# Moments that wait for a quarter of the residual, and a mask added in 64x64 tiles

## The chip, the cores and the metric

The kernel runs on one core of one Trainium2 chip. The metric is device time in microseconds (us) of a whole execution, the median of the runs shown; lower is better. One further execution was profiled, and all rows below are from it.

## The reference

A decoder of two layers on x of shape 8 x 256 x 256 (batch, sequence, model). Each layer adds three things to the residual, each computed from its layer norm:

```
x = x + L0_attn(ln(x))             # retention
x = x + L0_xattn(ln(x), ctx, mask) # cross attention, masked: x0
x = x + L0_ffn(ln(x))              # experts, top 1 of 8, hidden 1024: e0
x = x + L1_attn(ln(x))             # causal self-attention: a1
x = x + L1_xattn(ln(x), ctx)       # cross attention, no mask: x1
x = x + L1_ffn(ln(x))              # experts, top 2 of 8, hidden 704: e1
```

The masked cross attention has 16 heads of 16. With q, k and v projected from ln(x) and ctx:

```
scores = einsum('bhqd,bhkd->bhqk', q, k) / sqrt(16)
scores = where(mask[None, None], -1e9, scores)
attn   = softmax(scores, axis=-1)
ctx    = einsum('bhqk,bhkd->bhqd', attn, v)
```

and a projection of ctx with a bias follows. The mask has the same shape for all batches and heads, 256 x 256.

## The kernel before

The six stages run one after another, each in a block of its own: the five engines get their instructions in the order in which the code of the stage writes them, wait for each other on semaphores, and meet in a barrier between two blocks. The residual x stays in SBUF, 128 partitions by 16 tiles of 256 columns, two tiles a batch.

**Cross layer** (`cross_layer`, from line 1270). The work goes in head pairs, 8 a batch, 64 in all. Steps s run over batches and k over the pairs; in one step TensorE (loops at the end of `tensor`) does `scores_T` of batch s, `scores` of batch s + 1, and spread over the pairs `values`, the projections of later batches (line 80 to 82 in the profile) and the turning and output projection of batch s - 1. Two sets of scores are made. `scores` (L1833) gives queries x keys in the tile x_S, from which VectorE takes the row maxima with the mask added (`maximum`, L1577, four instructions and their readouts a pair). The maxima are turned, stored and loaded as two more rows of Qs. `scores_T` (L1812) gives keys x queries in x_T, two PSUM banks, one for each head of the pair (kk), as four f32 matmuls of 50 rows: kk = 0 in the rows 0 to 63 of the array and kk = 1 in the rows 64 to 127. In the masked layer the turned mask (masknegT, 128 partitions by 512 bf16 values, 0 or -1e30) is added in the same banks by a matmul with the identity for each bank (L1817):

```
for kk in range(2):
    last = pe.matmul(T2[:, kk * BANK:(kk + 1) * BANK], ident_bf[:, :], flat(masknegT[:, :, :]),
                     start=False, stop=True, skip_group_check=True)
last.then_inc(s_T, 1)
```

ScalarE then takes the exponential of both banks in one instruction (`exponent`, L1688) into x_PT. The next `scores_T` waits for it, since there is one x_T; in the same way the next `scores` waits for the maxima, since there is one x_S. `values` (L1852) multiplies x_PT by V in 32-column tiles. SyncE issues the stores and loads that regroup K and Q (k_store, k_load, q_store, q_load, m_store, m_load) in the order of its loop over s, which starts at -3.

**The seam from e0 to a1.** The experts of e0 add their rows into a DRAM copy of the residual, y_rows. At the end of the block SyncE waits for the last of these additions (L830), issues four loads of 512 KB, one for each four tiles (two batches) of x (L833), waits for all four (L837) and enters the barrier. The block of `self_layer` (from line 1988) has no code for SyncE. Its VectorE begins with `ln_stats(0)` (L2153, L2158), the rotary tables (L2136 to L2143), `ln_out(0)` (L2165), and the low parts of three weights (L2129, L2132), then the turned tables (L2147, L2148); ScalarE begins with the high parts of the weights (L2242); TensorE turns the tables and then h (L2322). The weights of a1 are loaded in e0.

`expert_layer` is also the last stage (e1); there it writes the output and reloads nothing.

Of the kernel before, what the change touches and what calls it, by code (L numbers as in the profile page):

```python
# [602 lines left out]
def expert_layer(nc, name, x, consts, w, top, hidden, next_loads, out=None):  # L603
# [21 lines left out]
    with ExitStack() as ctx:  # L625
# [158 lines left out]
        def _(sp):  # L784
# [46 lines left out]
            if out is None:  # L831
                for q in range(4):
                    sp.dma_start(x[:, q * 4:(q + 1) * 4, :],  # L833
                                 y_rows[q * 4 * P:(q + 1) * 4 * P, :].rearrange("(t p) n -> p t n", p=P))\
                      .then_inc(s_got[q], 16)
                for q in range(4):
                    sp.wait_ge(s_got[q], 16)  # L837
            else:
# [225 lines left out]
        def _(dve):  # L1064
# [186 lines left out]
            y_copy(GROUPS - 1)  # L1251


def cross_raws(nc, ctx, name, w, masked):
# [22 lines left out]
def cross_layer(nc, name, x, consts, w, raws, masked):  # L1277
# [15 lines left out]
    with ExitStack() as ctx:  # L1293
# [33 lines left out]
        if masked:  # L1327
            mask_f = sb("mask_f", [P, TT, SEQ])
            allmasked = sb("allmasked", [P, TT])
            anykey = sb("anykey", [P, TT])  # L1330
            anykey_b = sb("anykey_b", [P, TT, P])
            anykey_r = sb("anykey_r", [P, SEQ])
            masked_f = sb("masked_f", [P, TT, SEQ])
            maskneg = sb("maskneg", [P, TT, SEQ])
            summed = sb("summed", [P, 2, TT, SEQ])
            masknegT = sb("masknegT", [P, TT, SEQ], BF16)

        k_rows = nc.dram_tensor(f"{name}_k_rows", (DT, 2, HD, PAIRS, SEQ), F32).ap()
# [48 lines left out]
        def _(sp):  # L1387
# [51 lines left out]
            for n in range(3):  # L1439
                for kk in range(2):  # L1440
                    sp.dma_start(Ks[n][64 * kk + KQ:64 * kk + KM, :, :].bitcast(F32), ones[:, :, :].bitcast(F32))\
                      .then_inc(s_ones, 16)
            for s in range(-3, BATCH):
                if real(s + 2):
                    k_load(s + 2)
# [326 lines left out]
        def _(pe):  # L1772
# [28 lines left out]
            def scores_T(b, p):  # L1801
# [13 lines left out]
                if masked:  # L1815
                    for kk in range(2):
                        last = pe.matmul(T2[:, kk * BANK:(kk + 1) * BANK], ident_bf[:, :], flat(masknegT[:, :, :]),  # L1817
                                         start=False, stop=True, skip_group_check=True)
                last.then_inc(s_T, 1)
# [167 lines left out]

def self_layer(nc, name, x, consts, w, raws):

# [16 lines left out]
    with ExitStack() as ctx:  # L2006
# [116 lines left out]
        def _(dve):  # L2123
# [26 lines left out]

            def ln_stats(b):
                for t in range(TT):
                    dve.bn_stats(stats[:, t, :], x[:, 2 * b + t, :]).then_inc(s_stats, 1)  # L2153
# [283 lines left out]
def build(nc, t, out):  # L2437
    Scope.taken.clear()
    with ExitStack() as ctx:
# [37 lines left out]
        with ExitStack() as kept:  # L2477
            a1_raws, a1_loads = self_raws(nc, kept, "a1", a1)
            Scope.clear_semaphores(nc)
            expert_layer(nc, "e0", x, consts, e0, top=1, hidden=1024, next_loads=a1_loads + x1_loads)  # L2480
            self_layer(nc, "a1", x, consts, a1, a1_raws)
        cross_layer(nc, "x1", x, consts, x1, x1_raws, masked=False)
# [75 lines left out]
```

## Time and profile before

| what | value |
|---|---|
| median of 3 runs | 1847.13 us (1846.45 to 1847.49) |
| the profiled execution | 1849.68 us |
| its span, first to last instruction | 1847.8 us |
| TensorE matmul busy | 1576.9 us, 85% |
| TensorE weight load busy | 1323.6 us, 72% |
| VectorE busy | 1248.8 us, 68% |
| ScalarE busy | 935.2 us, 51% |
| GpSimd busy | 608.2 us, 33% |
| mean granted TensorE clock | 0.928 |
| HBM, mean over the span | 104 GB/s |
| x0's exponentials start | 287.67 to 471.00 us |
| last VectorE instruction of e0, first of a1 | 794.83, 811.71 us |

The shares are means over stages with different limits, so they don't tell what either place is worth; times such as 794.83 are us from the start of the span. The busy time of TensorE counts each matmul with its latency, and overlapping ones once.

### The profile page before, as it was taken

Reading aid. Unit: us, or ns where it says so; the run is one execution under the profiler, and the core shown is the slowest. Engines: PE = TensorE matmul, PEld = TensorE weight load, DVE = VectorE, ACT = ScalarE, POOL = GpSimd, SP = SyncE. Lnnn points to the kernel's source line nnn. Section 1 sums busy time; section 2 is a strip of 40 time slices with the busy share of each in tenths; the row PEclk is TensorE's granted clock in tenths of the full one; section 3 lists DMA queues with packets and bytes.
Section 4 is the critical chain, followed back from the end, with each engine's and each line's share of the span. In section 5 each row is a group of like instructions: output and inputs, shape, how many; then the busy total and the mean of one; then the engine's idle time right before and its main releaser. Section 6 shows DMA issues by size and latency. Waiting matters only on the chain. (4 is left out here: it accounts for less than half of the span.)

```text
span 1847.8 us, 37605 instructions
## 1 busy us (share of the span) xinstructions
PE 1576.9 (85%) x13744; PEld 1323.6 (72%) x13744; DVE 1248.8 (68%) x3317; ACT 935.2 (51%) x2256; POOL 608.2 (33%) x812
## 2 busy tenths in 40 slices
PE   4989659998669999937999999967888659999996
PEld 3777545664369999936777778745665349999996
DVE  3899566776479989835555555444766478888885
ACT  2222125554347777724555555542665336666663
POOL 1233132230113223215655665531221113334342
PEclk9999768999879999969999999995999869999998
DMA  4000055551457787830000000006662236667664
GB/s 142 1 1 0 1 124 127 120 112 24 135 188 201 218 228 207 261 84 1 2 1 1 1 2 1 1 20 151 139 135 61 96 110 203 196 185 211 189 199 98
DMA packets 123579, 193.07 MB, mean 104 GB/s; under 512 B 14617, under 2 KB 97241, under 8 KB 120281
## 3 DMA queue, kind: packets, MB, share of 16 engines
q1 hardware_dynamic: 108816, 170.89, 31.3%
q0 software_dynamic: 14592, 19.93, 6.1%
q8 instruction: 104, 1.70, 0.4%
q14 instruction: 67, 0.54, 0.1%
HBM read 154.94 MB, written 37.75 MB: 104 GB/s over the span
## 5 line engine op out<-in xcount | busy, mean ns | idle before, releaser
L976 PE MATMUL e_U<-e_XT_lo,e_WU_hi 128*128 128x256 f32 (+1 forms) x1032 | 298.7, 289 | 2.9 <-DVE e_XT_lo L1205 2.9
L977 PE MATMUL e_U<-e_XT_hi,e_WU_hi 128*128 128x256 f32 (+1 forms) x1032 | 292.7, 284 | 0.0
L978 PE MATMUL e_U<-e_XT_hi,e_WU_lo 128*128 128x256 f32 (+1 forms) x1032 | 292.4, 283 | 0.0
L863 POOL DMA_INDIRECT e_y<-e_YS,e_to_u x76 | 121.3, 1596 | 378.2 <-DVE e_YS L1215 185.3
L976 PEld LDWEIGHTS e_U<-e_XT_lo,e_WU_hi 128*128 128x128 f32 (+1 forms) x1032 | 192.9, 187 | 6.6 <-DVE e_XT_lo L1205 3.6
L977 PEld LDWEIGHTS e_U<-e_XT_hi,e_WU_hi 128*128 128x128 f32 (+1 forms) x1032 | 192.9, 187 | 0.0
L978 PEld LDWEIGHTS e_U<-e_XT_hi,e_WU_lo 128*128 128x128 f32 (+1 forms) x1032 | 192.8, 187 | 0.0
L1197 DVE TENSOR_TENSOR e_WU_lo<-e_WU,e_WU_hi 128x512 fp32r<-128x512 f32 (+1 forms) x258 | 172.2, 668 | 14.5
L2254 ACT ACTIVATE a_PR<-a_S,a_negmax 128x128 f32<-128x128 f32 (+1 forms) x256 | 105.8, 425 | 138.1 <-DVE a_negmax L2186 107.6
L1688 ACT ACTIVATE x_PT<-x_T 128x1024 f32<-128x1024 f32 x128 | 130.8, 1022 | 74.7 <-PE x_T L1817 49.2
L1029 ACT ACTIVATE e_WU_hi<-e_WU 128x512 fp32r<-128x512 f32 (+1 forms) x258 | 155.5, 603 | 0.0
L994 PE MATMUL e_Y<-e_WD_hi,e_H_lo 128*128 128x256 f32 x516 | 147.9, 287 | 1.0 <-DVE e_H_lo L1245 1.0
L995 PE MATMUL e_Y<-e_WD_hi,e_H_hi 128*128 128x256 f32 x516 | 145.8, 283 | 0.0
L996 PE MATMUL e_Y<-e_WD_lo,e_H_hi 128*128 128x256 f32 x516 | 144.7, 280 | 0.0
L2102 POOL TENSOR_TENSOR a_PR<-a_PR,a_rinv 128x128 f32<-128x128 f32 (+1 forms) x256 | 122.7, 506 | 61.9 <-DVE a_rinv L2190 61.9
L1577 DVE CUSTOM_DVE_ANT_0 x_summed<-x_S,x_maskneg 128x256 f32<-128x256 f32 x256 | 93.2, 420 | 40.4 <-PE x_S L1833 39.6
L2185 DVE TENSOR_REDUCE a_negmax<-a_S 128x1 f32<-128x128 f32 x128 | 35.9, 280 | 124.1 <-PE a_S L2366 124.1
L1245 DVE TENSOR_TENSOR e_H_lo<-e_HT,e_H_hi 128x256 fp32r<-128x256 f32 (+1 forms) x258 | 107.4, 416 | 2.9 <-ACT e_H_hi L1059 2.9
L1200 DVE TENSOR_TENSOR e_WD_lo<-e_WD,e_WD_hi 128x256 fp32r<-128x256 f32 (+1 forms) x258 | 107.6, 417 | 0.0
L1059 ACT ACTIVATE e_H_hi<-e_HT 128x256 fp32r<-128x256 f32 (+1 forms) x258 | 105.1, 407 | 3.4 <-DVE e_HT L1241 1.7
L1030 ACT ACTIVATE e_WD_hi<-e_WD 128x256 fp32r<-128x256 f32 (+1 forms) x258 | 104.8, 406 | 0.0
L1054 ACT ACTIVATE e_HT<-e_U 128x256 f32<-128x256 f32 x138 | 52.7, 382 | 101.1 <-PE e_U L978 101.1
(380 smaller groups left out, 4496.2 us busy)
## 6 DMA issues: line engine op xcount, KB each, us to landing
e_WU<-in_L_ffn_w SPq DMA_DIRECT2D x30, 1024.0 KB, 8.2
e_WU<-in_L_ffn_up_proj SPq DMA_DIRECT2D x23, 704.0 KB, 4.3
e_WU<-in_L_ffn_gate_proj SPq DMA_DIRECT2D x23, 704.0 KB, 5.7
e_WD<-in_L_ffn_w SPq DMA_DIRECT2D x15, 1024.0 KB, 12.8
e_WD<-in_L_ffn_down_proj SPq DMA_DIRECT2D x23, 640.0 KB, 7.6
x_k_rows<-x_K SPq DMA_DIRECT2D x16, 512.0 KB, 2.9
x_Ks<-x_k_rows SPq DMA_DIRECT2D x32, 256.0 KB, 4.3
x_q_rows<-x_Q SPq DMA_DIRECT2D x16, 512.0 KB, 2.9
```

What stands on the lines that cost most here:

```text
L863: pool.indirect_dma_start(out=y_rows, out_offset=where, in_=YS[n][:, t, :], in_offset=None, compute_op=ALU.add).then_inc(s_ys[n], 16)
L976: pe.matmul(o, hi, XT_lo[n][:, kk, :], start=(kk == 0), stop=False)
L977: pe.matmul(o, hi, XT_hi[n][:, kk, :], start=False, stop=False)
L978: last = pe.matmul(o, lo, XT_hi[n][:, kk, :], start=False, stop=(kk == DT - 1))
L994: pe.matmul(o, lo, WD_hi[0:size, m, :], start=(m == 0 and t == 0), stop=False, skip_group_check=True)
L995: pe.matmul(o, hi, WD_hi[0:size, m, :], start=False, stop=False, skip_group_check=True)
L996: last = pe.matmul(o, hi, WD_lo[0:size, m, :], start=False, stop=(m == NM - 1), skip_group_check=True)
L1029: act.activation(WU_hi[:, :, c:c + size], WU[n][:, :, c:c + size], ACT.Copy).then_inc(s_wuh, 1)
L1197: dve.tensor_tensor(WU_lo[:, :, c:c + size], WU[n][:, :, c:c + size], WU_hi[:, :, c:c + size], ALU.subtract).then_inc(s_wul, 1)
L1200: dve.tensor_tensor(WD_lo[0:size, m, :], WD[n][0:size, m, :], WD_hi[0:size, m, :], ALU.subtract).then_inc(s_wdl, 1)
L1688: act.activation(PT[n % RING][:, :, :, :].rearrange("p k t s -> p (k t s)"), T2[:, :], ACT.Exp, scale=SC)\
L2102: pool.tensor_tensor(p_, p_, rinv[:, n % RS, t:t + 1].broadcast_to([P, P * (t + 1)]), ALU.mult)\
```

## The change

Three edits. (1) SyncE no longer waits for the four reloads; their four semaphores are returned by `expert_layer`, handed to `self_layer`, and VectorE waits for one of them ahead of the moments of every even batch. (2) SyncE makes a copy of the turned mask in which the two halves of the partitions are exchanged. (3) The mask of each bank is added by two matmuls of 64 rows by 64 columns instead of one of 128 by 128: bank 0 from masknegT, bank 1 from the copy. The four of a pair use the four quarters of the array.

```diff
@@ expert_layer, sync
                     sp.dma_start(x[:, q * 4:(q + 1) * 4, :],
                                  y_rows[q * 4 * P:(q + 1) * 4 * P, :].rearrange("(t p) n -> p t n", p=P))\
                       .then_inc(s_got[q], 16)
-                for q in range(4):
-                    sp.wait_ge(s_got[q], 16)
...
+    return s_got
@@ cross_layer
             masknegT = sb("masknegT", [P, TT, SEQ], BF16)
+            masknegT_swapped = sb("masknegT_swapped", [P, TT, SEQ], BF16)
+            s_swapped = sem("mask_T_swapped")
@@ cross_layer, sync
             for s in range(-3, BATCH):
+                if s == -1 and masked:
+                    sp.wait_ge(s_maskn, 2)
+                    for h in range(2):
+                        sp.dma_start(masknegT_swapped[64 * (1 - h):64 * (2 - h), :, :], masknegT[64 * h:64 * (h + 1), :, :])\
+                          .then_inc(s_swapped, 16)
                 if real(s + 2):
                     k_load(s + 2)
@@ cross_layer, tensor, scores_T
                 if masked:
-                    for kk in range(2):
-                        last = pe.matmul(T2[:, kk * BANK:(kk + 1) * BANK], ident_bf[:, :], flat(masknegT[:, :, :]),
-                                         start=False, stop=True, skip_group_check=True)
+                    if n == 0:
+                        pe.wait_ge(s_swapped, 32)
+                    for kk, turned in enumerate((masknegT, masknegT_swapped)):
+                        for h in range(2):
+                            r = 64 * (h if kk == 0 else 1 - h)
+                            last = pe.matmul(T2[64 * h:64 * (h + 1), kk * BANK:(kk + 1) * BANK], ident_bf[r:r + 64, r:r + 64],
+                                             flat(turned[r:r + 64, :, :]), start=False, stop=True, skip_group_check=True)
                 last.then_inc(s_T, 1)
@@ self_layer, vector
             def ln_stats(b):
+                if b % 2 == 0:
+                    dve.wait_ge(x_ready[b // 2], 16)
                 for t in range(TT):
@@ build
-            expert_layer(nc, "e0", x, consts, e0, top=1, hidden=1024, next_loads=a1_loads + x1_loads)
-            self_layer(nc, "a1", x, consts, a1, a1_raws)
+            x_ready = expert_layer(nc, "e0", x, consts, e0, top=1, hidden=1024, next_loads=a1_loads + x1_loads)
+            self_layer(nc, "a1", x, consts, a1, a1_raws, x_ready)
```

TensorE at the first two pairs of the masked layer, before (the names in brackets are semaphores; x0_exp is raised by the exponential, x0_max by the maxima):

```order
L1817 MATMUL x_T<-x_masknegT,ident_bf 128x512 x2
L1833 MATMUL x_S<-x_Ks,x_Qs 128x256 [waits x0_max,x0_q_stacked,x0_k_stacked]
L1833 MATMUL x_S<-x_Ks,x_Qs 128x256 x3
L1861 MATMUL x_FB<-ident,x_NM 8x128 [waits x0_q_f,x0_max]
L1861 MATMUL x_FB<-ident,x_NM 8x128
L1812 MATMUL x_T<-x_Qs,x_Ks 128x256 [waits x0_exp]
L1812 MATMUL x_T<-x_Qs,x_Ks 128x256 x3
L1817 MATMUL x_T<-x_masknegT,ident_bf 128x512 x2
```

and in the change:

```order
L1828 MATMUL x_T<-x_masknegT,ident_bf 64x512 [waits x0_mask_T_swapped]
L1828 MATMUL x_T<-x_masknegT,ident_bf 64x512
L1828 MATMUL x_T<-x_masknegT_swapped,ident_bf 64x512 x2
L1844 MATMUL x_S<-x_Ks,x_Qs 128x256 [waits x0_max,x0_q_stacked,x0_k_stacked]
L1844 MATMUL x_S<-x_Ks,x_Qs 128x256 x3
L1872 MATMUL x_FB<-ident,x_NM 8x128 [waits x0_q_f,x0_max]
L1872 MATMUL x_FB<-ident,x_NM 8x128
L1819 MATMUL x_T<-x_Qs,x_Ks 128x256 [waits x0_exp]
L1819 MATMUL x_T<-x_Qs,x_Ks 128x256 x3
L1828 MATMUL x_T<-x_masknegT,ident_bf 64x512 x2
L1828 MATMUL x_T<-x_masknegT_swapped,ident_bf 64x512 x2
```

The order of the groups is the same; each pair has four mask matmuls for two, and the first waits once for the copy. SyncE, in the change, in the start-up of the masked layer:

```order
L1412 DMA x_k_rows<-x_K 128x4x256 [waits x0_k_stacked,x0_k_lo]
L1449 DMA x_masknegT_swapped<-x_masknegT 64x512 [waits x0_maskneg]
L1449 DMA x_masknegT_swapped<-x_masknegT 64x512
L1421 DMA x_Ks<-x_k_rows 16x2048 [waits x0_k_stored]
L1422 DMA x_Ks<-x_k_rows 32x2048
```

The two copies stand between the store of K of batch 1 and its load, and are the only rows added there.

## Rows read from the trace of the kernel before

**Rows 1.** Windows, one batch of x0: window, length, busy us of engines, clock, DMA share, GB/s.
```profile
319.99:344.94 24.95, 24.56 (x214) 15.22 (x212) 17.95 (x82) 14.10 (x20) 6.09 (x8) 1.00 0.61 134
```

**Rows 2.** Timeline of x0, one pair: start us, us, engine, line, operation, count, idle before.
```profile
360.94 0.50 PE L1812 MATMUL x_T<-x_Qs,x_Ks 50*128 50x256 f32 x4
361.37 0.61 PE L1817 MATMUL x_T<-x_masknegT,ident_bf 128*128 128x512 bf16 x2
361.90 0.50 PE L1833 MATMUL x_S<-x_Ks,x_Qs 48*128 48x256 f32 x4
362.01 1.03 ACT L1688 ACTIVATE x_PT<-x_T 128x1024 f32<-128x1024 f32 x1 [0.75 <-PE x_T L1817]
...
363.96 0.50 PE L1812 MATMUL x_T<-x_Qs,x_Ks 50*128 50x256 f32 x4
```

**Rows 3.** Timeline of x0, a pair in which x_T waits for the exponential.
```profile
369.19 0.51 PE L1812 MATMUL x_T<-x_Qs,x_Ks 50*128 50x256 f32 x4 [0.19 <-ACT x_PT L1688]
```

**Rows 4.** Timeline of TensorE, windows so narrow that few matmuls are merged.
```profile
360.94 0.38 PE L1812 MATMUL x_T<-x_Qs,x_Ks 50*128 50x256 f32 x2
...
361.16 0.28 PE L1812 MATMUL x_T<-x_Qs,x_Ks 50*128 50x256 f32 x2
...
361.60 0.38 PE L1817 MATMUL x_T<-x_masknegT,ident_bf 128*128 128x512 bf16 x1
...
365.36 0.42 PE L1852 MATMUL x_O<-x_PT,x_V 128*32 128x256 f32 x4
```

**Rows 5.** One line's instructions (L1852), four batches: min/median/max ns of one.
```profile
L1852 PE MATMUL x_O<-x_PT,x_V x256: 379/379/403, 320.7 to 415.9; 128*32 128x256 f32 x128
```

**Rows 6.** Timeline of x0, VectorE ahead of an x_S.
```profile
367.06 0.26 DVE L1613 RECIPROCAL x_rinv<-x_BB 128x16 f32<-128x16 f32 x1
...
369.99 0.08 DVE L1577 DVE_READ_ACCUMULATOR2_ANT x_NM<- 128x1 f32 x1
...
370.17 0.50 PE L1833 MATMUL x_S<-x_Ks,x_Qs 48*128 48x256 f32 x4
```

**Rows 7.** Timeline of x1 (no mask): one pair, and two exponentials a batch apart.
```profile
1406.04 0.50 PE L1812 MATMUL x_T<-x_Qs,x_Ks 50*128 50x256 f32 x4
1406.38 0.40 PE L1833 MATMUL x_S<-x_Ks,x_Qs 48*128 48x256 f32 x4
...
1331.51 1.02 ACT L1688 ACTIVATE x_PT<-x_T 128x1024 f32<-128x1024 f32 x1
...
1353.96 1.02 ACT L1688 ACTIVATE x_PT<-x_T 128x1024 f32<-128x1024 f32 x1
```

**Rows 8.** The seam from e0 to a1: timeline, SyncE's waits, the reload's landing.
```profile
801.74 2.02 SPq L833 DMA_DIRECT2D x<-e_y  x4
811.69 2.06 ACT L2242 ACTIVATE a_wq_hi<-a_raw_wq 128x2048 fp32r<-128x2048 f32 x1 [18.38 <-PEq L625]
811.71 0.75 DVE L2153 BATCH_NORM_STATS2 a_stats<-x 128x6 f32<-128x256 f32 x2 [16.19 <-PEq L625]
...
SPq L837 <- DMA x<-e_y: 7.4, 2, 6.1
...
DMA to landing us min/median/max: 3.9/6.1/7.9
```

**Rows 9.** The start of a1: timeline, and a window (busy us, clock).
```profile
814.54 2.35 DVE L2129 SCALAR_TENSOR_TENSOR a_wq_lo<-a_raw_wq,a_wq_hi 128x1024 fp32r<-128x1024 f32 x2
...
822.35 1.11 PE L2322 MATMUL a_FB<-ident,a_h 128*128 128x128 f32 x4 [7.21 <-DVE a_sinT L2148]
...
822.35:830.20 7.85, 6.28 (x22) 5.42 (x23) 1.98 (x3) 0.60 (x1) 0.86 (x2) 0.50 0.00 0
```

**Rows 10.** Start-up of x0: the turned mask, and SyncE's waits in x0.
```profile
248.34 0.68 DVE L1539 TENSOR_SCALAR x_masknegT<-x_BB 128x512 bf16<-128x512 f32 x1
...
SPq L1419 <- DMA x_k_rows<-x_K: 14.9, 8, 6.0
```

More of the change, by code:

```diff
@@ L1985, in self_raws, with self_layer @@
     return raws, loads
-def self_layer(nc, name, x, consts, w, raws):
+def self_layer(nc, name, x, consts, w, raws, x_ready):
     HD = 64
```

## The prediction

> **What bounds the kernel now.** The change touches two places, so I read two stretches, not the shares of the whole page. The first is the masked cross layer (x0), where the mask matmuls are; the second is the seam between the first expert layer (e0) and self-attention (a1), where SyncE waits for the residual.
>
> For x0 I took the busy time per batch of eight head pairs [rows 1]: 24.95 us a batch, TensorE busy 24.56 of it at the full clock, VectorE 17.95, ScalarE 14.10. So TensorE sets the pace. The reader should see in the timeline [rows 2] how it works through one pair: four x_T matmuls at 360.94, two mask matmuls at 361.37, four x_S at 361.90, with the exponential starting at 362.01 and ending at 363.04, long before TensorE comes back to x_T (the next is at 363.96). That is a margin of about 0.9 us, and most of the pairs have one like it. Two pairs a batch have none: there x_T waits for the exponential [rows 3]. There the chain mask, exponential, next x_T sets the time, and the mask is in that chain too.
>
> The seam: SyncE issues the four reloads from 801.74 to 803.76, waits 7.4 us in all, and the first instructions of a1 start at 811.69 and 811.71 [rows 8]. Landing takes 3.9 us at the shortest and 7.9 at the longest. The longest fits the last quarter: landed at 811.2, where SyncE's 7.4 us of waiting end, it was issued at 803.3, the start of the last of the four issues. The shortest must then be the first one, issued into an empty queue at 801.74: 805.6. From 811.71 VectorE works almost without a gap until 822.3, and TensorE's first real work, turning h at 822.35, waits for VectorE's last table [rows 9]. Nothing else is running, so every microsecond by which VectorE starts earlier should arrive at the end of the kernel.
>
> **Part 1, the wait for the reload.** Removed: SyncE's waits for four quarters. Added: VectorE waits for the quarter of a batch before the moments of batches 0, 2, 4 and 6. The barrier now only waits for SyncE to have issued. From the last landing to the first instruction of a1 it took 811.2 to 811.7, 0.5 us, so it can be over at 803.8 + 0.5 = 804.3, ahead of the landing of quarter 0 at 805.6. VectorE, stopped there, starts at 805.7 and not 811.7: **6.0 us less**. Queued behind that wait are the tables, the normalised h and the low parts of the weights, all needed by TensorE; they slide by the same 6.0. ScalarE starts 7.4 us earlier with the high parts, and that brings no more: its first high part is done at 813.75 and VectorE needs it at 814.54, so it already was early [rows 9]. The waits for quarters 1 to 3 cost nothing: the last lands at 811.2, and the moments of batch 2 come a whole batch and more after those of batch 0. The bounds: 7.4 less if the start could follow the barrier (quarter 0 landing as early as 804.3, which nothing shows), 4.7 if batch 0's quarter took the median 6.1 to land.
>
> **Part 2, the mask.** Before, for each of the 64 pairs, two 128x128 bf16 matmuls of 512 columns, 0.23 us from start to start and 0.30 from the second start to x_S [rows 2, 4]: 0.53 us. Now four 64x64 matmuls of 512 columns, one in each quadrant of the array, and four weight loads.
>
> Do quadrants run together? Nothing before uses 64x64 tiles, but both halves of it are there [rows 4]: the two row tiles of x_T are over in 0.38 together, which is what one takes, and the four 32-column tiles of x_O are over in 0.42 against 0.38 to 0.40 for one [rows 5]. So four starts spread over some 0.02 us. The weight load ahead of the first group is exposed: next to nothing for the mask now (0.61 for both is 0.23 and the 0.38 of the second alone), 0.024 for 32 columns (403 ns against 379) and 0.10 for 128 f32 columns (0.38 against 0.28 for x_T). For 64 columns I take 0.05, between them, nearest to the 32-column row. After the last start I keep the 0.30 of now. New stage: 0.05 + 0.02 + 0.30 = 0.37, against 0.53: **0.155 us a pair** (0.10 if the load costs all of its upper bound).
>
> How much of 64 x 0.155 = 9.9 us arrives? TensorE-bound pairs give all of it, and the pairs bound by the exponential too. VectorE takes some back. From the turned outputs at 367.06 to after 372 it works with no gap to speak of: normalising, the moments, two maxima [rows 6]. The x_S at 370.17 starts only 0.10 us after the maximum ahead of it ends at 370.07. That VectorE run starts after the mask of one pair, and two more masks follow before this x_S, so of 2 x 0.155 about 0.27 is lost to a new wait for VectorE in each batch. Seven batches have scores of a next batch beside them: 7 x 0.27 = 1.9, and some 0.4 for pairs with a narrow margin in the last two. So 9.9 - 2.3 = **7.6 us less**.
>
> The check on this from a layer without mask, x1: x_T to x_S takes 0.34 there and 0.96 here, so a mask costs 0.62, of which 0.43 is streaming and about 0.19 lies in going from one tile shape to another and back [rows 2, 7]. The change halves only the streaming.
>
> Also added: SyncE waits for the turned mask and issues two copies of 64 KB between the store and the load of K of batch 1. The mask is ready at 249.02, and the load of K behind it waits for its store, 6.0 us at the longest, which is in this start-up [rows 10]. Two issues of 0.5, as a reload's (2.02 / 4), fit in that wait, and TensorE needs the copy only at the first x_T, over 30 us after the mask is ready. Nothing, then; if the cover were gone, 1.0 us once.
>
> **The sum.** Profiled execution: 1849.68 us (span 1847.8). 1849.68 - 6.0 - 7.6 = 1836.1. The median of the runs, 1847.13, is 2.55 below the profiled time; on it the change gives 1847.13 - 13.6 = **1833.5 us**. The clock adds noise: TensorE idles at the seam, and from its first h until 830.2 it still has the lower clock (granted 0.50, 1.2 GHz) [rows 9]. Moving the stages by 8 and 14 us can place such a rise elsewhere. I allow 2 us either way.
>
> **The rivals.**
> *Tiles of one bank run after each other* (ends slower). The four go in the order: rows 0-63 into partitions 0-63 of bank 0, rows 64-127 into partitions 64-127 of the same bank 0, then the two crossed ones into bank 1. Everything that runs together in the rows either has one bank per row tile (x_T) or all 128 rows (x_O); two row tiles in one bank is shown nowhere. If the second waits for the first and the fourth for the third, and starts stay in order, there are three turns of 0.22 instead of one: last start at 0.05 + 0.44, then 0.30, so 0.79 against 0.53: 0.26 us more a pair, 17 us, all on TensorE. With part 1: 1847.1 + 17 - 6 = 1858. It decides from a stage of 0.62 (6.0 / 64 = 0.09 more than now). For it: no row shows the pairing. Against: the two write different partitions. The Trainium skill, in TensorEngine Tiling (Array Packing), under PSUM Pressure, says that different row tiles cannot be in one PSUM bank at a time; by that rule this rival would be the forecast. No run here shows it. I give it 0.11.
>
> *The quadrants gain nothing:* half concurrency, two turns of 0.22: the stage comes to 0.57, +0.04 x 64 = 2.6 us; 1847.1 - 6 + 2.6 = 1843.7. Both halves of the tiling running together in the rows speak against it. 0.06.
>
> *The seam doesn't open:* the barrier, or what SyncE does there, waits for transfers under way. Everywhere else SyncE's transfers are awaited ahead of a barrier, so no row excludes it. Then only part 2: 1839.5. 0.05.
>
> *No cost for changing shape* between the 64-row shapes: up to 0.19 a pair more. But an x1 batch without any mask takes 22.45 us (1331.51 to 1353.96) [rows 7] against 24.95, so 2.5 x 8 = 20 is a ceiling for the mask; I take half of the extra 12: 1847.1 - 6 - 7.6 - 6 = 1827.5. By the same page's Key Properties a change of tiling mode drains TensorE, and the mask's 64 columns are another mode than x_T's 128: by that rule this rival is out. The rows show a switch price for other pairs of shapes only. 0.08.
>
> **How the numbers follow.** Forecast 0.70 (both parts as worked out, 1830 to 1838 with the bounds and the clock). The range leaves out the serial tiles and the depth of the last rival: 1827 to 1843.5; it takes in the closed seam and nearly the quadrants that gain nothing. About 0.2% (3.7 us) is what a measurement can tell from no change. Faster: 0.70 + 0.05 + 0.08 and part of the 0.06, 0.85; the same 0.04; slower 0.11.
>
> **What would show it.** At the seam: first VectorE instruction of a1 some 4 us after the first reload is issued, ScalarE's ahead of it. In x0: four mask matmuls starting within about 0.03 us, x_S some 0.37 after the first, a batch of about 24.0 us in place of 24.95, and a wait of x_S for the maximum once a batch. Wrong: two or three groups of mask starts 0.22 apart; a batch at 24.95 or above; a1 starting at the last landing.

## The result, and the profile after

The changed kernel takes 1837.66 us, the median of 13 runs (1830.97 to 1843.4), against 1847.62 of the kernel before in 13 runs beside them (1842.32 to 1851.96). The ratio is 0.994, with a 95% interval of 0.9926 to 0.9954: 11.1 us less, between 8.5 and 13.7. The profiled execution took 1835.17 us, its span is 1833.3 us and the mean granted clock 0.925.

The two traces, cut at the same instructions (us from the start of the span; each mark is the start of its instruction):

| mark | before | after | the stretch up to it |
|---|---|---|---|
| first moments of x0 (BATCH_NORM_AGGREGATE) | 232.85 | 228.54 | -4.31 |
| first exponential of x0 | 287.67 | 281.74 | -1.62 |
| last exponential of x0 | 471.00 | 458.53 | **-6.54** |
| first reload issued | 801.74 | 789.18 | -0.09 |
| first turn of h in a1 | 822.35 | 803.75 | **-6.04** |
| last row maximum of a1 | 1210.83 | 1193.36 | +1.13 |
| first exponential of x1 | 1282.80 | 1266.96 | +1.63 |
| last exponential of x1 | 1447.31 | 1434.26 | +2.79 |
| end of the span | 1847.82 | 1833.31 | -1.46 |

The two places of the change hold 12.58 of the 14.51 us. The first row of the table is not the change's: no instruction ahead of that mark is changed. Over the 12 profiles of the experiments the same mark lies between 228.4 and 233.0. The two added copies stand in the second row and show no cost: that stretch is 53.2 us with them and 54.8 before, and over the experiments 53.3 to 55.7 with the copies and 53.3 to 56.4 without.

The +5.55 behind a1's start was not forecast, and it isn't shown to be the change's. In the profiles of experiments that leave these stretches alone, a1's takes 387.6 to 389.3 us (389.6 in the change), the one up to x1's first exponential 71.0 to 74.6, and x1's own 164.5 to 167.3, once 170.9. In the second of them the granted clock moved between the two profiles: the same 263 matmuls, at a mean clock of 0.68 instead of 0.73, take 1.63 us more. x1 is read below.

One batch of x0, and the first one (windows: window, length, busy us of the engines in the order of [rows 1], granted clock, DMA share, GB/s):

```profile
329.39:353.34 23.95, 23.03 (x235) 15.19 (x231) 17.82 (x84) 14.06 (x22) 6.09 (x7) 1.00 0.53 124
281.74:305.40 23.66, 22.44 (x203) 14.23 (x205) 15.65 (x78) 12.99 (x19) 6.06 (x7) 0.85 0.58 131
```

The batch takes 23.95 us, where [rows 1] has 24.95. One pair, and then a pair with a wait (timeline: start us, us, engine, line, operation, count, idle before it and its releaser):

```profile
333.27 0.50 PE L1819 MATMUL x_T<-x_Qs,x_Ks 50*128 50x256 f32 x4
...
333.70 0.40 PE L1828 MATMUL x_T<-x_masknegT,ident_bf 64*64 64x512 bf16 x2
...
333.71 0.40 PE L1828 MATMUL x_T<-x_masknegT_swapped,ident_bf 64*64 64x512 bf16 x2
...
334.04 0.50 PE L1844 MATMUL x_S<-x_Ks,x_Qs 48*128 48x256 f32 x4
...
338.13 0.50 PE L1819 MATMUL x_T<-x_Qs,x_Ks 50*128 50x256 f32 x4 [0.21 <-ACT x_PT L1695]
338.56 0.40 PE L1828 MATMUL x_T<-x_masknegT,ident_bf 64*64 64x512 bf16 x2
...
339.09 0.09 DVE L1584 DVE_READ_ACCUMULATOR2_ANT x_NM<- 128x1 f32 x1
...
339.23 0.50 PE L1844 MATMUL x_S<-x_Ks,x_Qs 48*128 48x256 f32 x4 [0.26 <-DVE x_NM L1584]
```

The four quadrant matmuls start within 0.01 us of each other, and from the first of them to x_S it takes 0.34 us, where [rows 2] has 0.53. (In the second pair only one row of the four quadrants is shown.) In the second pair it takes 0.67 us: x_S waits for VectorE's maximum, read out until 339.18. That is the wait that the prediction expected behind [rows 6]; the 0.10 us of room that x_S had there has turned into 0.33 us of waiting.

A second new wait was not expected: TensorE waits for the low part of the normalised hidden state (x_hT_lo), which VectorE makes. What TensorE waited for in the four batches behind the first (waits: engine, line and what it waited for: us in total, times, longest us), first before, from 309.99 to 409.77, then after, from 305.40 to 401.27:

```profile
PE x_T L1812 <- ACT x_PT L1688: 0.7, 4, 0.2
```

```profile
PE x_FB L80 <- DVE x_hT_lo L1595: 1.2, 4, 0.3
PE x_S L1844 <- DVE x_NM L1584: 1.0, 4, 0.3
PE x_T L1819 <- ACT x_PT L1695: 0.8, 4, 0.2
```

The seam (timeline, and the reload's landing):

```profile
789.18 2.02 SPq L833 DMA_DIRECT2D x<-e_y  x4
791.89 2.05 ACT L2255 ACTIVATE a_wq_hi<-a_raw_wq 128x2048 fp32r<-128x2048 f32 x1 [11.15 <-PEq L625]
793.11 0.75 DVE L2166 BATCH_NORM_STATS2 a_stats<-x 128x6 f32<-128x256 f32 x2 [10.15 <-DMA x<-e_y]
...
803.75 1.11 PE L2335 MATMUL a_FB<-ident,a_h 128*128 128x128 f32 x4 [7.21 <-DVE a_sinT L2159]
...
DMA to landing us min/median/max: 3.9/5.5/7.1
```

The moments that count here are VectorE's BATCH_NORM_STATS2. It starts 3.93 us after the first issue (9.97 before, [rows 8]), now let go by the reload itself, and ScalarE 2.71 us after it. TensorE's first h comes 14.57 us after the issue instead of 20.61.

### The profile page after: what moved, and what is told of

Same layout as the page of the kernel before. It is cut to its first block and busy times, and to the rows that moved or that the text cites. A ratio compares the mean times of both kernels' runs of the same rounds, so it can differ in the third digit from the quotient of the medians.

```text
span 1833.3 us, 37860 instructions
## 1 busy us (share of the span) xinstructions
PE 1564.2 (85%) x13872; PEld 1323.0 (72%) x13872; DVE 1247.1 (68%) x3317; ACT 934.9 (51%) x2256; POOL 608.1 (33%) x812
```

## The experiments

All are edits of the changed kernel unless said otherwise. "Batch" is the time between the first exponentials of neighbouring batches of x0, while a later batch's scores lie beside it.

### The two parts apart

The seam alone (the kernel before, with the four waits moved to VectorE and the old mask):

> The reload edit alone, the mask as before. Theory: from the first reload's issue to VectorE's first instruction of a1 3.9 us (10.0 before), x0 from its first to its last exponential unchanged at 183.3 us, time 6.0 us less than before. Rival (the reload edit pays less than its seam, since the clock gives part back later): the seam is 3.9 us but the time is only 0 to 4 us less.

Measured: 1843.15 us in 12 runs, ratio 0.9965 (0.9947 to 0.9983), 6.5 us less.

```profile
801.23 2.02 SPq L833 DMA_DIRECT2D x<-e_y  x4
...
805.15 0.75 DVE L2155 BATCH_NORM_STATS2 a_stats<-x 128x6 f32<-128x256 f32 x2 [10.26 <-DMA x<-e_y]
```

(timeline of the seam). The first moments come 3.92 us after the first issue, and x0 stays as it was, 183.28 us between its first and last exponential. TensorE's first turn of h comes 14.56 us after the first issue, 20.61 before. So the seam opens by itself and is worth its 6.0 us.

The mask alone (the kernel before, with the copy and the quadrants):

> The mask edit alone, SyncE waiting for the four reloads as before. Theory: first mask matmul to x_S 0.34 us instead of 0.53, x0 from first to last exponential 176.8 us instead of 183.3, seam 10.0 us, time 6.5 us less than before. Rival (what the mask frees is lost outside x0): x0 176.8 but the time only 0 to 4 us less.

Measured: 1845.73 us in 12 runs, ratio 0.9978 (0.9957 to 0.9998), 4.1 us less, where 7.6 was forecast (6.5 just before this run) and the interval holds all three. x0 takes 182.43 us from its first to its last exponential, not the 176.8 expected. The window of x0's first batch:

```profile
286.32:315.61 29.29, 27.44 (x197) 16.96 (x201) 15.60 (x78) 12.91 (x20) 6.05 (x7) 0.65 0.46 111
```

The later batches take 23.98 us, as with both parts. But the first one takes 29.29 at a mean clock of 0.65, where the kernel before took 22.32 at the full clock:

```profile
287.67:309.99 22.32, 21.07 (x184) 12.40 (x188) 15.69 (x76) 12.92 (x19) 6.05 (x7) 1.00 0.58 130
```

So in this execution the start of the layer gave back 7 us. The clock had risen 5.5 us before the batch, and fell 1.3 us into it. A window inside its first batch has the lower of the two levels, 1.2 GHz, all along, while TensorE is busy 19.99 of 20.48 us:

```profile
287.65:308.13 20.48, 19.99 (x120) 12.10 (x120) 9.68 (x48) 7.29 (x10) 3.62 (x6) 0.50 0.48 110
```

This kernel also shows what one profile of the old seam is worth. SyncE waits for all four reloads in it, as before, yet VectorE starts 8.84 us after the first issue and not 9.97: from issue to landing it took 6.8 us at the longest, and 7.9 before (timeline):

```profile
801.60 2.02 SPq L833 DMA_DIRECT2D x<-e_y  x4
...
810.44 0.75 DVE L2164 BATCH_NORM_STATS2 a_stats<-x 128x6 f32<-128x256 f32 x2 [15.51 <-PEq L625]
```

### VectorE waits for all four quarters

```diff
-                if b % 2 == 0:
-                    dve.wait_ge(x_ready[b // 2], 16)
+                if b == 0:
+                    for q in range(4):
+                        dve.wait_ge(x_ready[q], 16)
```

> The change, but VectorE waits for all four reloads ahead of the first moments. Theory: what counts is when VectorE may start, not the barrier: VectorE's first instruction of a1 comes 8.6 to 9.4 us after the first issue instead of 3.9, so the time is 4.7 to 5.5 us above the change, although ScalarE starts 2.7 us after the issue as in the change. Rival (the earlier barrier and ScalarE's head start carry the gain): the time is within 2 us of the change.

Measured: 1843.24 us in 10 runs, ratio 0.9968 (0.9947 to 0.9988). Timeline of the seam:

```profile
792.30 2.02 SPq L833 DMA_DIRECT2D x<-e_y  x4
795.03 2.04 ACT L2256 ACTIVATE a_wq_hi<-a_raw_wq 128x2048 fp32r<-128x2048 f32 x1 [11.14 <-PEq L625]
801.11 0.76 DVE L2167 BATCH_NORM_STATS2 a_stats<-x 128x6 f32<-128x256 f32 x2 [15.00 <-DMA x<-e_y]
```

ScalarE starts 2.73 us after the first issue, as early as in the change, and VectorE only after 8.81: 4.9 us later than in the change, and the time is about 5.2 us longer (0.9968 against 0.994, whose intervals just overlap). With the old waits, in the mask alone, it was 8.84. So handing the wait for all four to VectorE, with the earlier barrier and ScalarE's head start, brings nothing by itself; waiting for one quarter instead of four is the whole of the gain in the seam.

### One bank for each row tile

```diff
-                    for kk, turned in enumerate((masknegT, masknegT_swapped)):
+                    for kk in range(2):
                         for h in range(2):
-                            r = 64 * (h if kk == 0 else 1 - h)
+                            r = 64 * kk
+                            turned = masknegT if h == kk else masknegT_swapped
```

> The change, with each PSUM bank written by one row tile alone (rows 0 to 63 both halves of bank 0, rows 64 to 127 both halves of bank 1). Theory: two row tiles in one bank cost nothing while they write different partitions: the four still start within 0.01 to 0.03 us, stage 0.34, x0 176.8, time as the change. Rival (sharing a bank costs something in each pair, though the starts don't show it): the stage or x0 is shorter here, x0 by over 1 us.

Measured: 1837.53 us in 7 runs, ratio 0.9931 (0.9907 to 0.9955). Timeline of one pair (the first and the last row stand for three groups), and the window of a later batch:

```profile
338.92 0.40 PE L1829 MATMUL x_T<-x_masknegT,ident_bf 64*64 64x512 bf16 x1
...
338.93 0.40 PE L1829 MATMUL x_T<-x_masknegT,ident_bf 64*64 64x512 bf16 x1
339.26 0.50 PE L1845 MATMUL x_S<-x_Ks,x_Qs 48*128 48x256 f32 x4
...
337.43:361.41 23.98, 23.07 (x235) 15.22 (x231) 17.87 (x84) 14.05 (x21) 6.07 (x7) 1.00 0.58 129
```

Starts, stage (0.34 us) and batch are those of the change, which puts two row tiles into one bank at once. Sharing the bank costs nothing here. The slow first batch shows here too, 29.26 us at a mean clock of 0.65, so x0 as a whole took 183.92 us and not the 176.8 expected.

### The quadrants twice

The loop over the four quadrants runs twice (`list(enumerate(...)) * 2`); the mask is added twice.

> The change with the four quadrant matmuls of the mask issued twice (the mask is added twice, which leaves a hidden score hidden). It measures the price of four 64x64 matmuls of 512 columns alone, free of the switch of the tile's shape. Theory: the four start within 0.01 us of each other and share the array, so the second turn costs one pass of 512 columns, 0.21 to 0.22 us: stage from the first mask matmul to x_S 0.55 us beside 0.33 us, batch period of x0 24.9 to 25.7 us. So of the 0.33 us some 0.11 us is the switch of shape and not the columns. Rival: the quadrants in one bank run after one another, then the second turn costs 0.33 us or more and the stage 0.66 us or more.

Measured (one time, 1844.12 us), timeline:

```profile
333.42 0.50 PE L1819 MATMUL x_T<-x_Qs,x_Ks 50*128 50x256 f32 x4
333.85 0.40 PE L1828 MATMUL x_T<-x_masknegT,ident_bf 64*64 64x512 bf16 x2
...
334.09 0.38 PE L1828 MATMUL x_T<-x_masknegT,ident_bf 64*64 64x512 bf16 x2
...
334.41 0.50 PE L1844 MATMUL x_S<-x_Ks,x_Qs 48*128 48x256 f32 x4
```

Four quadrants cost one pass, 0.24 us from start to start; the stage is 0.56. The batch is 25.09 us, 1.1 more than the change: of 8 x 0.22 = 1.8 us some 0.6 doesn't arrive, as much as in the change.

### No mask in the transposed scores

This kernel leaves the mask out of the exponential's input in x0; the row maximum still has it.

> The change without the mask's matmuls into the transposed scores of x0: the causal and key mask is left out of the exponential's input there (the row maximum still has it). It bounds what any lighter mask could bring. Theory: the stage from the last transposed scores to x_S falls from 0.33 to about 0 us, but of the 8 x 0.33 = 2.6 us in a batch only about half arrives, because the exponential on ScalarE and the maximum on VectorE bound more pairs: period of x0's batches 22.3 to 23.0 us beside 23.98, time 7 to 13 us below the change where the clock is the same, 1825 to 1831 us. Rival: ScalarE and VectorE already bound the batch, period 23.5 us or more and a time within 4 us of the change. If the clock at x0's start falls with the matmul work taken away, the first batch takes 27 us or more.

Measured: 1833.1 us in 4 runs, ratio 0.9908 (0.9873 to 0.9943). Timeline of two pairs, and a batch's window:

```profile
333.86 0.51 PE L1819 MATMUL x_T<-x_Qs,x_Ks 50*128 50x256 f32 x4
334.20 0.40 PE L1839 MATMUL x_S<-x_Ks,x_Qs 48*128 48x256 f32 x4
...
337.03 0.51 PE L1839 MATMUL x_S<-x_Ks,x_Qs 48*128 48x256 f32 x4 [0.95 <-DVE x_NM L1584]
...
328.22:351.06 22.84, 19.35 (x201) 13.95 (x197) 17.76 (x84) 13.65 (x21) 6.09 (x7) 1.00 0.63 141
```

From x_T to x_S: 0.34 us without a mask, 0.77 with quadrants, 0.96 with the old mask, 0.99 with quadrants twice. So the quadrants cost 0.43, of which one pass is 0.24 and the switch to the mask's matmuls and back about 0.19. The switch changes the tile's shape and the data type (f32 to bf16) together, and no kernel takes the two apart. The batch falls only to 22.84, as forecast, since the wait for the maximum grows to 0.95. Yet the time, some 6 us below the change by the ratios, stays above the 1825 to 1831 us that were expected: two later batches of x0 took 24.2 and 24.4 us in this profile, at a mean clock of 0.93, and x1 took 170.90 us:

```profile
351.06:375.25 24.19, 20.94 (x201) 14.79 (x198) 17.77 (x84) 13.77 (x22) 6.09 (x7) 0.93 0.52 119
```

### The old mask in the first batch only

```diff
+                    if b == 0:
+                        for kk in range(2):
+                            last = pe.matmul(T2[:, kk * BANK:(kk + 1) * BANK], ident_bf[:, :], flat(masknegT[:, :, :]),
+                                             start=False, stop=True, skip_group_check=True)
+                    else:
...
```

> The change with the old mask (two 128x128 matmuls) in the first batch of each cross layer, the quadrants in the other seven. Theory: the changed kernel's spread comes from x0's first batch, which in some executions runs at a granted clock of 0.5 for its whole length (29.3 us in the profiles of the mask alone and of the bank by row tile) where the profile of the change has 23.7. If the lighter mask is what lets that happen, the old mask there prevents it: first batch 22.3 to 25.0 us, the other batches 24.0, no executions around 1842 to 1843 us, and a median of 1834 to 1836 us against 1837.7 of the change. Rival: the clock's phase at the start of x0 varies whatever the mask is: then this kernel shows the same spread as the change, and a median 1 us higher (eight pairs of each layer dearer by 0.2 us each), 1838 to 1841 us.

Measured: 1839.16 us in 8 runs (1833.7 to 1844.52), ratio 0.9935 (0.9913 to 0.9957). Window of the first batch:

```profile
284.66:306.98 22.32, 21.18 (x189) 12.60 (x193) 15.89 (x78) 12.92 (x18) 6.07 (x7) 1.00 0.57 128
```

The profile has the first batch at the full clock, but the spread and the median are those of the rival, and a later batch of x0 ran at a mean clock of 0.92 (22.12 us, beside 20.58 in the change). So x0 took 176.98 us, as in the change (176.79). The kernel doesn't tell whether the lighter mask lets the clock stay low in the first batch.

### The cross layers' moments one pair earlier

```diff
-                    if k == 2 and real(s + 3):
+                    if k == 1 and real(s + 3):
                         ln_stats(s + 3)
```

> The change with the cross layers' moments of the next batches on VectorE issued after pair 1 and not after pair 2. Theory: of the shorter mask stage x0 gets back 0.97 us of 1.56 us in a batch, because scores x_S wait at pair 4 for the maximum on VectorE (0.26 us in the profile of the change), which is late by the work between; one pair earlier there is slack, so the batch period falls from 23.98 to 23.6 to 23.8 us and the time by 1 to 3 us (1835 to 1837 us beside 1837.7). Rival: the wait only moves to another pair (the moments delay the maximum of pair 3 instead of pair 4), period 23.9 to 24.2 us and no difference in the time.

Measured: 1829.73 us in 6 runs, ratio 0.9896 (0.9869 to 0.9924), the fastest of all. Timeline of the pair that waited, then windows of a batch of x0, a batch of x1 and the stretch from x1's first to its last exponential:

```profile
338.94 0.40 PE L1828 MATMUL x_T<-x_masknegT,ident_bf 64*64 64x512 bf16 x2
...
339.28 0.50 PE L1844 MATMUL x_S<-x_Ks,x_Qs 48*128 48x256 f32 x4
...
329.77:353.42 23.65, 23.00 (x235) 15.22 (x231) 17.99 (x84) 14.05 (x22) 6.11 (x7) 1.00 0.56 128
...
1331.06:1352.63 21.57, 19.40 (x200) 14.03 (x196) 15.87 (x25) 13.98 (x22) 4.83 (x6) 1.00 0.61 138
...
1266.37:1424.86 158.49, 136.97 (x1382) 95.38 (x1380) 106.56 (x160) 99.34 (x142) 26.92 (x34) 0.97 0.47 106
```

and of the change, windows of two neighbouring batches of x1 and of the same stretch:

```profile
1310.79:1333.25 22.46, 19.57 (x200) 14.06 (x196) 15.80 (x25) 13.98 (x22) 4.80 (x6) 1.00 0.67 150
1333.25:1357.05 23.80, 21.16 (x200) 14.85 (x196) 15.80 (x25) 14.10 (x23) 4.80 (x6) 0.93 0.56 124
...
1266.96:1434.26 167.30, 143.70 (x1382) 99.31 (x1380) 106.25 (x160) 99.58 (x143) 26.80 (x34) 0.93 0.44 101
```

That is some 8 us below the change (0.9896 against 0.994), where 1 to 3 were expected. In x0 the wait is gone (the stage is 0.34 again) and the batch is 0.33 us shorter, as the theory said. The larger part was not foreseen: x1, which has no mask, loses 8.8 us. Its batches go from 22.46 to 21.57, and those at a mean clock of 0.93, which take 23.8, are not there any more. At the full clock a batch is 0.86 to 0.90 us shorter, and four of them make 3.5 of the 8.8. The 5.3 that are left are an estimate of what the clock gave; beside the kernel before, whose x1 took 164.5 us, the whole is 6.0.

### The same with the old mask

The kernel before, with that edit alone.

> The kernel before with one edit alone: the cross layers' moments after pair 1 and not pair 2. It asks whether the change's mask and the place of the moments are worth more together than apart. Theory: with the old mask the wait at pair 4 in x0 is short, since the maximum has 0.2 us more to finish in each pair, so x0's batches stay at 24.9 us (24.7 to 24.95), and only x1, which has no mask, gains: batches 22.45 to 21.6 us as with the change, some 5 us in x1 together with what the clock gives. Time 0.9965 to 0.9985 of before. Rival: the wait is there with either mask, then x0's batches fall to 24.6 us or less and the ratio is 0.9955 or lower.

Measured: 1843.0 us in 12 runs, ratio 0.9977 (0.9961 to 0.9992). The window of a batch of x0:

```profile
338.02:362.97 24.95, 23.95 (x214) 15.21 (x212) 18.10 (x82) 14.11 (x21) 6.11 (x7) 1.00 0.55 121
```

With the old mask the batch of x0 stays at 24.95; the earlier moments are worth nothing there until the mask is lighter. So the lighter mask is worth 1.00 us a batch with the moments late and 1.30 with them early. x1 gains with either mask (158.37 us from its first to its last exponential, 6.1 below the kernel before). The times give 4.3 us, between 1.5 and 7.2, which holds the 6.1. The profiled execution (1848.24) is the slowest of the 12: its x0 took 186.19 us, its first batch at a mean clock of 0.85.

### A smaller first transfer

```diff
-                for q in range(4):
-                    sp.dma_start(x[:, q * 4:(q + 1) * 4, :],
-                                 y_rows[q * 4 * P:(q + 1) * 4 * P, :].rearrange("(t p) n -> p t n", p=P))\
+                for q, (a, b) in enumerate(((0, 2), (2, 4), (4, 8), (8, 12), (12, 16))):
+                    sp.dma_start(x[:, a:b, :], y_rows[a * P:b * P, :].rearrange("(t p) n -> p t n", p=P))\
...
-                if b % 2 == 0:
-                    dve.wait_ge(x_ready[b // 2], 16)
+                if b < 2 or b % 2 == 0:
+                    dve.wait_ge(x_ready[b if b < 2 else b // 2 + 1], 16)
```

> The change with the reload in five transfers (256, 256, 512, 512 and 512 KB), the first moments waiting for the first 256 KB. Theory: the first moments start when the first transfer has landed; its landing is issue, a fixed part and a part that grows with what the 16 engines move. The change shows 3.93 us after the first issue for 512 KB and landings 1.6 us apart, so 256 KB is worth 0.8 us: first moments 3.0 to 3.3 us after the first issue. Rival: the landing of a first transfer is fixed (the 2.0 us of four issues and the spread over queues): 3.7 to 4.0 us, nothing gained.

Measured (one time, 1831.51 us), timeline of the seam:

```profile
789.74 2.49 SPq L833 DMA_DIRECT2D x<-e_y  x5
...
792.67 0.75 DVE L2165 BATCH_NORM_STATS2 a_stats<-x 128x6 f32<-128x256 f32 x2 [9.31 <-PEq L625]
```

2.93 us after the first issue, 1.00 less than in the change, and now VectorE and ScalarE start together (ScalarE at 792.65), 0.4 us after the last issue ends: the landing (2.7 us at the shortest) is ahead of the barrier. So the barrier is now what bounds the start, and one more issue would put some 0.5 us (2.49 for five, 2.02 for four) in front of it. The single time doesn't tell what the 1.00 us is worth.

### Self-attention's causal mask in quadrants

```diff
                 for r in range(4):
-                    cols = S[r][:, :].rearrange("p (a c) -> p a c", c=P)[:, 0::3, :]
-                    pe.matmul(cols, ident_bf[:, :], maskneg[:, :, :], start=False, stop=True, skip_group_check=True)\
-                      .then_inc(s_S, 1)
+                    for h in range(2):
+                        q = 64 * (h if r % 2 == 0 else 1 - h)
+                        turned = maskneg if r % 2 == 0 else maskneg_swapped
+                        cols = S[r][64 * h:64 * (h + 1), :].rearrange("p (a c) -> p a c", c=P)[:, 0::3, :]
+                        last = pe.matmul(cols, ident_bf[q:q + 64, q:q + 64], turned[q:q + 64, :, :],
+                                         start=False, stop=True, skip_group_check=True)
+                    last.then_inc(s_S, 1)
```

> The change with self-attention's causal mask added in 64x64 quadrants too (eight matmuls of 256 columns in four places of the array, in place of four 128x128 ones). Theory of the cross layers carried over: four quadrants share the array, so the mask's four passes become two, 0.1 to 0.2 us less in each of the 32 groups if TensorE's turn is what bounds a group there, 0 to 2.6 us in all as the row maxima and the exponential bound most groups. Rival: the stage is no part of what bounds self-attention (its stretch from the first turn to the last row maximum 389.6 us as in the profile of the change, within 1 us), or the quadrants' switch of shape costs what the passes save. Then the time is that of the change, 0.994 within its interval.

Measured: 1838.66 us in 12 runs, ratio 0.9966 (0.9945 to 0.9988). Timeline of TensorE in one group:

```profile
1008.07 0.30 PE L2389 MATMUL a_S<-a_maskneg,ident_bf 64*64 64x256 bf16 x2
...
1008.20 0.27 PE L2389 MATMUL a_S<-a_maskneg,ident_bf 64*64 64x256 bf16 x2
...
1008.41 0.55 PE L2398 MATMUL a_TRP<-ident,a_PR 128*128 128x128 f32 x3
```

and the same group in the change:

```profile
1002.63 0.61 PE L2379 MATMUL a_S<-a_maskneg,ident_bf 128*128 128x256 bf16 x4
1003.07 0.49 PE L2387 MATMUL a_TRP<-ident,a_PR 128*128 128x128 f32 x3
```

The mask to the next turn takes 0.34 us instead of 0.44, two passes for four, but a new change of shape is in it, and of the 0.10 the following matmuls keep 0.05. TensorE's seven waits for VectorE's a_RB grow from 4.7 to 5.1 us in all. From the first turn of h to the last row maximum it is 390.56 us beside 389.61 in the change and 387.6 to 389.3 in the experiments that leave a1 alone, so nothing is gained there. The second mask also puts four casts (0.96 us) on VectorE between the first moments and h: turn 11.74 us after the moments instead of 10.64. The rival stands. In the profile the edit costs 1.1 us at the seam and 1 to 3 in the stretch; by the ratios (0.9966 against 0.994, whose intervals just overlap) it may cost more, and the profiled execution is one of the faster ones of a spread from 1835.8 to 1852.85 us.

### All three together

> The change with three more edits: the cross layers' moments of the next batches after pair 1 (as in the kernel with that edit alone), the reload's first 512 KB split in two transfers of 256 KB with VectorE's first moments waiting for the first of them, and self-attention's causal mask in 64x64 quadrants. Theory: the parts add up: x0's batches 23.6 us and x1's 21.6 us as in the kernel with the moments alone, self-attention's first moments 3.1 to 3.4 us after the first issue beside 3.93 us (0.5 to 0.8 us gained), and what the causal mask gives below. So 1 to 3 us below the kernel with the moments alone, ratio 0.986 to 0.9895 to the kernel before. Rival: the parts that came before them (clock, ScalarE in self-attention) bound the rest, and it stands at the moments' 0.9896 within its interval.

Measured: 1833.61 us in 6 runs, ratio 0.9928 (0.99 to 0.9956); its profile has a span of 1824.8 us, 1.2 below that of the moments alone. The moments' own 0.9896 lies just outside it, on the fast side, and the two intervals overlap: no gain over them is shown, and a small loss is as likely. At the seam the first moments come 2.93 us after the first issue, and TensorE's first h 14.67 us after it (14.57 in the change): the shorter reload gives 1.0 us and the causal quadrants take it back. The moments with the shorter reload and without the quadrants, which the parts suggest as best, was not tried.

## Why the prediction was right, point by point

**The seam** (forecast 6.0 us, measured 6.04 in the profile and 6.5 with 3.3 either way in the times). The estimate of the first landing, 3.9 us after an issue into an empty queue, was the right one to take from [rows 8]: in the kernels with the change's four reloads and waits it is 3.90 to 3.99. The other end of the sum was luckier. With the old waits VectorE started 9.97 us after the first issue before, 10.08 with the old mask and the earlier moments, and 8.84 with the mask alone, so from profile to profile the same edit is worth 4.9 to 6.1 us, and one trace of before could not tell that.

**The quadrants run together**, and the rival of serial tiles is out. The Trainium skill, in TensorEngine Tiling (Array Packing), under PSUM Pressure, says that different row tiles cannot access one PSUM bank at the same time. The trace disagrees: two row tiles in one bank start within 0.01 us, and a kernel with a bank for each row tile has the same 23.98 us a batch. So the rule didn't hold here, where the tiles write different partitions.

**The stage** was forecast at 0.37 and is 0.34. The term that was mis-sized is the weight load's 0.05: from x_T to the first mask matmul it takes 0.43 us, as in [rows 2], so nothing of it shows. After the last start it takes 0.33, not the 0.30 that was kept. The saving is 0.19 to 0.20 us a pair, not 0.155.

**What arrives** was forecast at 24.95 - 8 x 0.155 + 0.27 = 23.98 us a batch, and 23.95 to 23.99 was measured, by two errors that cancel: 8 x 0.195 = 1.56 saved, 0.56 to 0.60 lost. Of that the wait for the maximum is 0.33, which the moments one pair earlier gave back within 0.01 us. The rest is the wait for x_hT_lo, 0.30 in each batch, which the prediction didn't have and which stays with the earlier moments. The wait for the exponential stands once a batch, before and after, and not twice as the prediction read it; in its other pair the exponential ends 0.06 us ahead of x_T.

**The whole of x0.** The new wait for the maximum stands in four batches, and the one for x_hT_lo in these and the first, not in the seven that the prediction charged. In the last three batches VectorE makes no more moments or hidden states for later ones, and 1.23 to 1.39 us of the 1.56 arrive. Batches 2 to 8 together save 7.88 us, all of them at the full clock in both profiles, where 7.6 was forecast for all eight. Then the first batch took 1.34 us more than before and not about 1.2 less (21.13 us at the full clock, with the earlier moments, beside 22.32), so x0 as a whole gave 6.54.

**The price of the switch**, half of which the fourth rival took away, is still there: 0.19 us a pair with one pass (0.77 - 0.34 - 0.24), 0.17 with two of them (0.99 - 0.34 - 2 x 0.24) and 0.16 with the old mask (0.96 - 0.34 - 2 x 0.23). About half lies ahead of the mask (0.43 from x_T to it, where 0.34 is the time to the next group without a mask) and half behind it. The same page's Key Properties say that a change of mode drains TensorE. The trace shows a price that agrees with that, but the data type changes at the same two places.

**The sum.** The whole came out at -11.1 and not -13.6, which is at the edge of its interval (8.5 to 13.7), though the two places measured -12.6 in the profile. The term that was too small is "2 us either way" for the clock: x0's first batch with quadrants took from 21.1 to 29.3 us as the clock was granted (21.13 at 1.00, 23.66 at 0.85, 29.3 at 0.65), and x1 164.5 to 170.9. Parts of 6.5 and 4.1 us in the times fit 11.1 together, so what is short is the mask's 7.6, within its interval. That the first batch is what makes it short is argued, not shown.

Windows of 0.8 us over the start of x0 show two different things in it. In five profiles (the change, all four quarters, the causal quadrants, no mask, and the old mask with the earlier moments) the lower clock of the start-up lasts until 4.6 to 7.7 us into the first batch. The last of these has the old mask:

```profile
287.89:313.07 25.18, 23.83 (x181) 14.39 (x188) 15.70 (x76) 13.05 (x19) 6.11 (x7) 0.85 0.49 113
```

So a late rise is not the lighter mask's. In three others (the mask alone, a bank for each row tile, the smaller first transfer) the clock had risen ahead of the first batch, fell early in it and stayed at 1.2 GHz for 20.5, 20.5 and 3.4 us. All three have the quadrants; none of the four profiles with the old mask in the first batch has such a fall, nor has the one with the quadrants twice, nor the two with quadrants and the earlier moments. With one execution each, that points to the lighter mask and doesn't show it; the experiment with the old mask in the first batch didn't decide it either.

## What to carry to other kernels

Look for what the reader of a transfer needs first, and let that engine wait for that part, not the issuing engine for all of it; the price of the old way can be read off as the last landing less the first (811.2 - 805.6 = 5.6 us here, and 0.5 from there to the first instruction), but with the old waits that start varied by up to 1.2 us between profiles. When one engine's work is made lighter, another engine's longest unbroken run can decide how much arrives: here one line that moved VectorE's moments one pair forward was worth nothing in the masked layer before the change and 0.33 us a batch after it. A small tile pays where its passes run beside each other. The switch to the mask's matmuls and back cost 0.16 to 0.19 us here with one pass and with two, so a mask half as long is not half as dear.

## What the runs showed of the hardware that was not expected

- At x0's start TensorE may run at 1.2 GHz for 20 us while it is busy 27.4 of 29.3 us in the first batch, and the batch then takes 29.3 instead of 23.7 or 21.1 us. Two of the six profiles whose kernels issue matmuls of the same number and shapes there, with VectorE's moments at the same place, show it; the other four have a mean clock of 0.85 to 0.92 in that batch, and none has the full clock throughout.
- x1's batches had a mean clock of 0.93 and took 23.8 us in the change, and 22.46 at the full clock. With the moments one pair earlier, TensorE waits less in each batch (19.40 busy of 21.57 us, before 19.57 of 22.46), and three profiles of such kernels have x1 at 158.4 to 158.9 us, against 164.5 to 170.9 of the profiles without that edit. So a wait of under 1 us a batch seems to be paid twice, once as a wait and once in the clock. That is not shown: no kernel tried the one without the other.
- With TensorE's work cut further, less of it showed: without any mask matmul in x0 the batch was 1.1 us shorter at the full clock, and two later ones fell back to 24.2 and 24.4 us at 0.93, above the 23.95 of the change.
